# Turning a third of the first step's pair products on VectorE, spreading W0 through HBM, and reordering gathers and G2

## The chip, the cores and the metric

One Trainium2 chip; the program runs on all 8 cores, which lie on two dies (cores 0 to 3 and 4 to 7). Each core takes 64 of the 512 batch rows and holds all weights; the cores exchange nothing. The metric is the device time of the slowest core in microseconds (us), the median of several runs. The engines are named PE (TensorE), PEld (its weight loads), DVE (VectorE), ACT (ScalarE), POOL (GpSimd) and SP (SyncE, which here only issues DMAs).

## What is computed

Embeddings of 32 fields are gathered, go through three layers of a compressed interaction network (each multiplies the running feature maps with the embeddings, pair by pair, and mixes the pairs with a weight matrix), and the sums over the 64 embedding columns feed a small tower.

```python
e = stack([tbl_f[ids[:, f]] for f in range(32)], axis=1)      # 512 x 32 x 64
h, outs = e, []
for i, (W, b) in enumerate([(W0, b0), (W1, b1), (W2, b2)]):     # 128 outputs each
    Wr = W.reshape(128, h.shape[1], 32)
    nxt = einsum('bjk,bzk,ojz->bok', h, e, Wr) + b[None, :, None]
    h, o = (nxt[:, :64], nxt[:, 64:]) if i < 2 else (h, nxt)
    outs.append(o)
z = sum(concatenate(outs, axis=1), axis=2)
h = relu(concatenate([z, dense_ctx], 1) @ W_top1 + b_top1)
y = relu(h @ W_top2 + b_top2) @ W_top3
```

## The kernel before

All arithmetic is FP32. The 64 rows of a core are worked in four **steps** of 16 samples (8 tiles of two samples; `STEPS`, `TILES`). For a step n:

- POOL gathers the embedding rows into `E` with indirect DMAs, two for each half v of the 32 fields (`lookups`, L302). PE turns each half (`x_transposes`, L342) and ACT copies it to `X_fields` (`x_evac` counts the halves and steps copied).
- DVE multiplies the symmetric pairs of fields: four products of 144 columns for each of the 8 tiles (`pairs`, L765), 576 columns in all, which have to be turned so that pairs lie on partitions before W0 can mix them. This happens in two ways. In **step 0** PE turns them in ten `units` (L354, 4 transposes each), ACT copies each unit to `PT` (L639, counted by `unit_evac`), and PE multiplies each of five chunks of 128 pairs with `W0T` into one PSUM bank, `H_BANK` (`h_matmuls`, L363; the fifth chunk has 64 pairs). In **steps 1 to 3** DVE turns them in 32x32 blocks (`turn_part`, L789, counted by `pt_ready`) as 18 columns of 32 pairs, in four parts of 4, 5, 4 and 5 columns, and PE multiplies them with `W0R` in row tiles of 32, one PSUM bank for each row tile (`h_later`, L390). `W0R` is W0 laid out for these row tiles; SP makes it from `W0T` with 16 DMAs from SBUF to SBUF (L265), on marks set by ACT's copies.
- H goes through ACT (`h_copy` L644, `h_later_copy` L658), is turned by PE (L374, L402), lands in `H_T` (`ht_ready`), and PE forms `T` from it and the untransposed products, tile by tile (`t_matmuls`, L424 and L426), which ACT copies out (`t_copy`, L242, `t_copied`).
- From `T` and `W1d` PE forms `G2`: `g2_whole` (L453) and `g2_mirrored` (L490), with `b1` added by L473; a matmul of zeros (`g2_opening`, L434) first opens the bank of the upper half.

PE's program is one written order: step 0's prologue, then the T of step 0 interleaved with the four parts of `h_later(1)`, then for n = 1 to 3 `g2_whole(n-1)`, the turning of H(n), `t_matmuls(n)` and `g2_mirrored(n-1)`, and at the end the last G2 and the tower. Two kinds of filler keep PE at work early: 13 matmuls of zeros at the start and 5 + 2 behind the first two turns of `E` (`WAKING`, `STAYING_AWAKE`, L507). SP issues the later loads in one order, each on a mark (`piece`, L257); `W1d` comes in eight pieces. Sums over the 64 columns are taken by DVE from `PT` (`first_sums`, `later_sums`), folded by PE at the end (`FOLDED`, L562), joined by ACT (L718) and multiplied by `W0z` (L571).

## Time and profile before

| | us |
|---|---|
| median of 3 runs | 107.94 (106.99 to 109.14) |
| the profiled execution | 108.48 |
| its span on the slowest core (core 5) | 106.7 |
| spans of cores 0 to 3 | 104.0, 103.7, 104.1, 103.8 |
| spans of cores 4 to 7 | 105.8, 106.7, 105.6, 104.7 |
| PE busy on core 5 | 98.7 (93%) |
| DVE, ACT, POOL busy on core 5 | 64.4, 42.8, 26.9 |

The span runs from the first to the last instruction of a core; the 1.8 us between 106.7 and 108.48 lie around it. A busy share is an average over the whole span: the prologue of the first 23 us has other limits than the rest.

### The profile page before, as it was taken

To read this page: it belongs to the slowest core of one execution; us is meant where nothing else is said; L and a number is where in the kernel's file an instruction comes from. 1 tells how busy PE (TensorE), PEld (TensorE's weight loads), DVE (VectorE), ACT (ScalarE), POOL (GpSimd) and SP (SyncE) were. 2 spreads that over 40 slices of the span, in tenths; PEclk is the share of its full clock that TensorE was granted. 3 is DMA by queue.
4 is the path that set the end of the run, shared out by engine and by line. 5 is a ranking of instruction groups with operands and counts; after the bars stand their busy time and mean duration, and the time that the engine had idled before them with its cause. 6 is when DMAs were issued, how large, how long until landed. Compare 5 with 4: busy or idle time off the path is not lost.

```text
span 106.7 us, 4193 instructions; the slowest of 8 cores (103.7 to 106.7 us)
## 1 busy us (share of the span) xinstructions
PE 98.7 (93%) x1938; PEld 70.9 (66%) x1938; DVE 64.4 (60%) x70; ACT 42.8 (40%) x86; POOL 26.9 (25%) x34
## 2 busy tenths in 40 slices
PE   5986799579999999999999999999999999999981
PEld 2333446124455787778879678878877789999770
DVE  1046932999996099999999999999900000101121
ACT  4011745344456602679340467403077761101030
POOL 0778887560045108401400000210000040000000
PEclk9999999995999999999999999999999999999999
DMA  2610344258824000314340111455220000000000
GB/s 28 138 26 12 70 87 86 65 110 135 194 49 115 12 6 0 68 52 91 114 100 4 55 50 56 106 159 126 61 48 0 6 0 6 0 6 6 0 0 0
DMA packets 6421, 5.99 MB, mean 56 GB/s; under 512 B 1523, under 2 KB 5876, under 8 KB 6404
## 3 DMA queue, kind: packets, MB, share of 16 engines
q1 hardware_dynamic: 5892, 5.21, 20.0%
q0 software_dynamic: 512, 0.53, 3.9%
q8 instruction: 15, 0.25, 1.0%
q14 instruction: 2, 0.02, 0.1%
HBM read 5.07 MB, written 0.00 MB: 48 GB/s over the span
## 4 chain that ended last, share of the span: by engine, by line
PE 83%; DMA 4%; ACT 4%; POOL 3%; issue 2%; DVE 2%; ACTq 0%; DVEq 0%
PE psum L424 16%; PE psum L453 15%; PE psum L490 13%; PE psum L390 13%; PE psum L354 5%; PE psum L363 4%; POOL E L302 3%; PE psum L402 2%; DMA E<-table,row_ids 2%; PE psum L601 2%; PE psum L473 2%; PE psum L578 2%; DMA lookup<-ids_and_starts 2%; DVE products L765 1%; ACT H_sb L658 1%
## 5 line engine op out<-in xcount | busy, mean ns | idle before, releaser
L242 ACT COPY T_sb<-psum 128x640 f32<-128x640 f32 x32 | 21.3, 736 | 23.9 <-PE psum L426 23.9
L765 DVE TENSOR_TENSOR products<-X 128x1152 f32<-128x1152 f32 x16 | 21.2, 1344 | 9.6 <-issue 5.0
L302 POOL DMA_INDIRECT E<-table,row_ids x16 | 19.5, 1222 | 20.8 <-DVE sums L812 8.8
L424 PE MATMUL psum<-products,H_T 64*64 64x304 f32 x128 | 20.1, 440 | 0.1
L426 PE MATMUL psum<-products,H_T 64*64 64x304 f32 x128 | 20.1, 441 | 0.0
L453 PE MATMUL psum<-T_sb,W1d 128*64 128x144 f32 x256 | 17.4, 289 | 0.0
L453 PEld LDWEIGHTS psum<-T_sb,W1d 128*64 128x64 f32 x256 | 15.3, 137 | 1.8 <-issue 1.7
L490 PEld LDWEIGHTS psum<-T_sb,W1d 64*64 64x64 f32 x704 | 15.4, 134 | 1.6 <-issue 0.2
L789 DVE STREAM_TRANSPOSE PT<-products 128x1024 f32<-128x1024 f32 (+1 forms) x12 | 16.1, 1360 | 0.0
L490 PE MATMUL psum<-T_sb,W1d 64*64 64x112 f32 (+6 forms) x704 | 15.9, 238 | 0.0
L819 DVE TENSOR_REDUCE sums_later<-PT 128x32 f32<-128x1024 f32 (+1 forms) x12 | 15.3, 1337 | 0.0
L390 PE MATMUL psum<-PT,W0R 32*64 32x256 f32 x432 | 13.9, 387 | 0.0
L424 PEld LDWEIGHTS psum<-products,H_T 64*64 64x64 f32 x128 | 8.7, 138 | 6.1 <-issue 1.9
L390 PEld LDWEIGHTS psum<-PT,W0R 32*64 32x64 f32 x432 | 9.6, 135 | 4.2 <-issue 2.5
L329 POOL TENSOR_TENSOR G_sb<-G_sb,G_part 128x256 f32<-128x256 f32 x3 | 2.2, 734 | 34.2 <-ACT G_part L674 34.2
L426 PEld LDWEIGHTS psum<-products,H_T 64*64 64x64 f32 x128 | 8.7, 138 | 0.1
L827 DVE COPY G_wrapped<-psum 128x128 f32<-128x128 f32 x1 | 0.3, 291 | 13.5 <-PE psum L453 13.5
L639 ACT COPY PT<-psum 128x512 f32<-128x512 f32 (+1 forms) x10 | 5.4, 586 | 5.4 <-PE psum L354 3.8
L501 PE MATMUL psum<-zeros 128*128 128x512 bf16 x13 | 5.7, 628 | 1.2 <-DVE zeros L741 1.2
L363 PE MATMUL psum<-PT,W0T 128*64 128x512 f32 (+1 forms) x20 | 5.4, 617 | 1.3 <-ACT PT L639 1.3
L658 ACT ACTIVATE H_sb<-psum,half_b 128x512 f32<-128x512 f32 x6 | 3.8, 684 | 7.0 <-PE psum L390 7.0
L354 PEld LDWEIGHTS psum<-ident,products 128*128 128x128 f32 (+1 forms) x40 | 4.3, 136 | 3.4 <-issue 1.6
(79 smaller groups left out, 79.7 us busy)
## 6 DMA issues: line engine op xcount, KB each, us to landing
W1d<-w1d SPq DMA_DIRECT2D x8, 128.0 KB
W2c<-w2c SPq DMA_DIRECT2D x8, 128.0 KB, 2.6
W0R<-W0T SPq DMA_DIRECT2D x16, 40.0 KB
W1h<-w1h SPq DMA_DIRECT2D x4, 128.0 KB, 2.6
Wt<-wt SPq DMA_DIRECT2D x4, 128.0 KB
E<-table,row_ids POOLq DMA_INDIRECT x16, 3.6
Wt_z<-wt_z SPq DMA_DIRECT2D x1, 256.0 KB
W0T<-w_pairs SPq DMA_DIRECT2D x1, 160.0 KB
```

Source lines behind the costliest of these rows:

```text
L242: return copy(T_slots[:, :, first:first + 2], t_bank(n, i).rearrange("p h c -> p c h"))
L302: nc.gpsimd.indirect_dma_start(out=E[:, n, v, K * h:K * h + K], out_offset=None, in_=table, in_offset=bass.IndirectOffsetOnAxis(ap=row_ids ...
L354: last = nc.tensor.transpose(bank[:, P * i:P * i + P], pairs, ident[:, :])
L363: last = mm(H_BANK[C * quad:C * quad + C], W0T[rows, chunk, :], PT[rows, chunk, 4 * quad:4 * quad + 4, :].rearrange("p t k -> p (t k)"), s ...
L390: last = mm(H_LATER[out, q], W0R[r, j % Q, j // Q, :], pt_later(n)[r, j].rearrange("p t r -> p (t r)"), start=(j < 2), stop=(j >= COLUMNS ...
L424: mm(out[0:C, HF:SLOTS], weights, products[r, n % 2, t, CROSSES:PRODUCTS], start=True, stop=True, tile_position=(C * h, 0))
L426: last = mm(out[C:P, 0:HF + PAIRS], weights, products[r, n % 2, t, 0:HF + PAIRS], start=True, stop=True, tile_position=(C * h, C))
L453: last = mm(whole[C * v:C * v + C, smp * k:smp * (k + DIAGONALS)], W1d[:, HF * v + k, :], T[:, row:row + HF * (DIAGONALS - 1) + 1:HF, :], ...
L490: last = mm(out[C * served:C * served + C, smp * z:smp * (z + count)], W1d[half, HF * served + k, :], T[half, at:at - (HF - 1) * (count - ...
L765: return tt(products[:, n % 2, :, first:first + HALF_PAIRS].rearrange("p t (d z) -> p t d z", z=HF), z, y, ALU.mult)
L789: nc.vector.transpose(pt_later(n)[:, j0:j1].rearrange("p j t r -> p t j r"), products[:, n % 2, :, SQUARES + 32 * j0:SQUARES + 32 * j1] .r ...
L819: nc.vector.reduce_sum(sums_later[:, columns, TILES * (n - 1):TILES * n], pt_later(n)[:, columns], axis=mybir.AxisListType.X).then_inc(sum ...
```

## The change

Step 0's products are split: chunks 0 to 2 (columns 0 to 11 of 32 pairs) go the old way, by PE and ACT; columns 12 to 17 (a third) are turned by DVE, in two transposes of three columns right behind the four products of step 0, and PE multiplies them with `W0R` in row tiles (`h_squares`). So that both kinds can add into the same sums, H of step 0 now lies in four PSUM banks (`H_FIRST`, one for each block of 32 columns), and each of the three chunks of W0 is multiplied in eight matmuls of 128 columns instead of two of 512. `W0R` is needed earlier: SP writes the joined W0 to HBM in one DMA (`w0_sum`), waits for it, and reads it back in eight, the last two chunks first. The halves of step 1's fields are turned at two places and copied one by one. The marks of `W1d` and of the gathers of steps 2 and 3 are later ones, since the old ones no longer exist. `g2_opening` is gone (the b1 matmul opens the bank); the first step's G2 starts with 6 rows of fields instead of 4; the two fillers behind the second turn of `E` are gone. The sums of the third turned by DVE go through `FOLDED`, which grows from 120 to 160 columns, and ACT joins them with four copies instead of two.

```diff
-CHUNKS = 5
+CHUNKS, FIRST_CHUNKS = 5, 3
-NU = CHUNKS * QUADS
+NU = FIRST_CHUNKS * QUADS
...
+FIRST_COLUMNS = (4 * FIRST_CHUNKS, 15, COLUMNS)
...
-WAKING, STAYING_AWAKE = 13, (5, 2)
+WAKING, STAYING_AWAKE = 13, (5, 0)
...
-        sums_later = sb("sums_later", [P, CHUNKS * Q, LATER * TILES])
+        sums_later = sb("sums_later", [P, CHUNKS * Q, STEPS * TILES])
...
+        w0_sum = nc.dram_tensor("w0_sum", [P, CHUNKS * C], FP32, kind="Internal").ap()
...
-        H_BANK = psum[:, 2, :]
+        H_FIRST = psum[:, 0:Q, 0:4 * 32]
...
@@ -257,16 +263,18 @@
                 sp.dma_start(out[:, cols * i:cols * (i + 1)], in_[:, cols * i:cols * (i + 1)]).then_inc(landed, 16)
 
 
-            for r, mark in enumerate(((x_evac, 2), (unit_evac, 1), (unit_evac, 2), (unit_evac, 4))):
-                sp.wait_ge(*mark)
-                if r == 0:
-                    sp.wait_ge(w0_ready, 1)
-                for q in range(Q):
-                    sp.dma_start(W0R[32 * r:32 * r + 32, q], W0T[32 * q:32 * q + 32, :, :]).then_inc(w0r_in, 16)
-
-            piece((unit_evac, 5), b1_sb[:, :], b1_rows, b1_in)
-            for i, mark in enumerate(((unit_evac, 6), (unit_evac, 7), (unit_evac, 8), (unit_evac, 9),
-                                      (unit_evac, 10), (h_evac, 1), (t_copied, 1), (pt_ready, 2))):
+
+            sp.wait_ge(w0_ready, 1)
+            sp.dma_start(w0_sum, W0T[:, :, :].rearrange("p b o -> p (b o)")).then_inc(w0_out, 16)
+            sp.wait_ge(w0_out, 16)
+            w0_quadrants = w0_sum.rearrange("(q i) (b o) -> i q b o", q=Q, o=C)
+            for chunks, landed in ((slice(FIRST_CHUNKS, CHUNKS), w0r_last_in), (slice(0, FIRST_CHUNKS), w0r_in)):
+                for r in range(Q):
+                    sp.dma_start(W0R[32 * r:32 * r + 32, :, chunks], w0_quadrants[:, :, chunks]).then_inc(landed, 16)
+
+            piece((x_evac, 3), b1_sb[:, :], b1_rows, b1_in)
+            for i, mark in enumerate(((x_evac, 4), (h_evac, 1), (ht_ready, 1), (t_copied, 1),
+                                      (pt_ready, 1), (t_copied, 3), (pt_ready, 2), (t_copied, 5))):
                 piece(mark, W1d[:, :, :].rearrange("p z o -> p (z o)"), w1d, w1d_in, 8, i)
             piece((sums_ready, 2), W0z[:, :, :].rearrange("p b o -> p (b o)"), w0z_pairs, w0z_in)
...
-                pool.wait_ge(x_evac, 2 if n == 0 else n + 2)
+                pool.wait_ge(x_evac, 2 if n == 0 else n + 3)
...
-            lookups(2, marks=((unit_evac, 4), (unit_evac, 6), (unit_evac, 8), (unit_evac, 10)))
+            lookups(2, marks=((ht_ready, 2), (t_copied, 2), (t_copied, 3), (t_copied, 5)))
             field_copies(1)
-            lookups(3, marks=((sums_ready, 1), (sums_ready, 3), (sums_ready, 5), (ht_ready, 4)))
+            lookups(3, marks=((sums_ready, 4), (h_evac, 4), (ht_ready, 3), (ht_ready, 4)))
...
-                first, last_chunk = chunk == 0, chunk == CHUNKS - 1
+                if chunk == 0:
+                    pe.wait_ge(x_evac, 2)
                 pe.wait_ge(unit_evac, QUADS * (chunk + 1))
-                rows = slice(0, CHUNK_ROWS[chunk])
-                for quad in range(QUADS):
-                    last = mm(H_BANK[C * quad:C * quad + C], W0T[rows, chunk, :],
-                              PT[rows, chunk, 4 * quad:4 * quad + 4, :].rearrange("p t k -> p (t k)"),
-                              start=first, stop=last_chunk, tile_position=(0, C * quad))
-                if last_chunk:
+                for q in range(Q):
+                    for quad in range(QUADS):
+                        mm(H_FIRST[C * quad:C * quad + C, q], W0T[:, chunk, :],
+                           PT[:, chunk, 4 * quad:4 * quad + 4, 32 * q:32 * q + 32],
+                           start=(chunk == 0), stop=False, tile_position=(0, C * quad))
+
+            def h_squares(part):
+
+                if part == 0:
+                    pe.wait_ge(w0r_last_in, 16 * Q)
+                pe.wait_ge(first_turned, part + 1)
+                for j in range(FIRST_COLUMNS[part], FIRST_COLUMNS[part + 1]):
+                    for quad in range(QUADS):
+                        for q in range(Q):
+                            r = slice(32 * q, 32 * q + 32)
+                            last = mm(H_FIRST[C * quad:C * quad + C, q], W0R[r, j % Q, j // Q, :],
+                                      pt_later(0)[r, j, 4 * quad:4 * quad + 4].rearrange("p t r -> p (t r)"),
+                                      start=False, stop=(j == COLUMNS - 1), tile_position=(32 * q, C * quad))
+                if part == 1:
                     last.then_inc(h_ready, 1)
...
-                        pe.wait_ge(x_evac, 3)
+                        pe.wait_ge(h_evac, 2)
+                        pe.wait_ge(x_evac, 4)
...
-            def g2_opening(n):
-                whole, high_rows = g2_banks(n)
-                if 1 <= n < STEPS - 1:
-                    pe.wait_ge(g2_copied, n)
-                mm(high_rows, zeros[:, 0:P], zeros[:, 0:HF * SMP], start=True, stop=False, skip_group_check=True)
-
...
-                               start=False, stop=False, tile_position=(C * h, C * v), skip_group_check=True)
+                               start=(h == 1), stop=False, tile_position=(C * h, C * v), skip_group_check=True)
...
@@ -518,15 +536,14 @@
             units(0, 4)
             pe.wait_ge(w0_ready, 1)
             h_matmuls(0)
-            units(4, 6)
+            units(4, NU)
+            pe.wait_ge(unit_evac, 4)
+            x_transposes(1, 0, X_HALVES[1][0]).then_inc(x_tr, 1)
             h_matmuls(1)
-            units(6, 8)
-            pe.wait_ge(x_evac, 1)
-            later_fields(1)
             h_matmuls(2)
-            units(8, NU)
-            h_matmuls(3)
-            h_matmuls(4)
+            h_squares(0)
+            x_transposes(1, 1, X_HALVES[1][1]).then_inc(x_tr, 1)
+            h_squares(1)
             h_transposes()
...
-                g2_whole(n - 1, 0, 4)
+
+                ahead = 6 if n == 1 else 4
+                g2_whole(n - 1, 0, ahead)
                 if n == 1:
                     later_fields(2)
-                g2_opening(n - 1)
                 h_turned(n)
-                g2_whole(n - 1, 4, HF)
+                g2_whole(n - 1, ahead, HF)
...
-            g2_opening(3)
             g2_whole(3, 0, 6)
...
-                    nc.scalar.activation(H_sb[:, 2 * half:2 * half + 2, :].rearrange("p t k -> p (t k)"),
-                                         H_BANK[:, 2 * P * half:2 * P * (half + 1)], ACT.Identity,
-                                         bias=small[:, B0:B0 + 1]).then_inc(h_evac, 1)
+                    nc.scalar.activation(H_sb[:, 2 * half:2 * half + 2, :].rearrange("p t (q r) -> p q t r", q=Q),
+                                         H_FIRST[:, :, C * half:C * half + C].rearrange("p q (t r) -> p q t r", t=2),
+                                         ACT.Identity, bias=small[:, B0:B0 + 1]).then_inc(h_evac, 1)
...
+            def x_half_copy(n, v):
+                act.wait_ge(x_tr, 2 * n + v + 1)
+                x = X_fields[:, TILES * n:TILES * n + TILES, v]
+                fields = X_HALVES[n][v].rearrange("p (t f) -> p t f", f=HF)
+                copy(x[:, :, 0:HF], fields)
+                copy(x[:, :, HF:ROUND], fields[:, :, 0:ROUND - HF]).then_inc(x_evac, 1)
+
+            x_half_copy(0, 0)
+            x_half_copy(0, 1)
+            unit_copies(0, NU)
+            x_half_copy(1, 0)
+            x_half_copy(1, 1)
...
-                copy(sums[:, :, SMP:B].rearrange("p c (s h) -> p c s h", h=2)[:, :, :, h],
-                     FOLDED[:, h].rearrange("p (c s) -> p c s", c=CHUNKS)).then_inc(sums_joined, 1)
+                joined = sums[:, :, :].rearrange("p c (s h) -> p c s h", h=2)[:, :, :, h]
+                folded = FOLDED[:, h].rearrange("p (c s) -> p c s", c=CHUNKS)
+                copy(joined[:, FIRST_CHUNKS:, 0:TILES], folded[:, FIRST_CHUNKS:, 0:TILES])
+                copy(joined[:, :, TILES:], folded[:, :, TILES:]).then_inc(sums_joined, 1)
...
+            nc.vector.memset(sums_later[:, 0:FIRST_COLUMNS[0], 0:TILES], 0.0)
...
                     ht_add(n - 1)
+                if n == 1:
+                    dve.wait_ge(x_evac, 4)
                 times_part(1)
...
-                for i in range(CHUNKS):
+                for i in range(FIRST_CHUNKS):
                     dve.wait_ge(unit_evac, QUADS * (i + 1))
-                    rows = slice(0, CHUNK_ROWS[i])
-                    nc.vector.reduce_sum(sums[rows, i, 0:SMP], PT[rows, i].rearrange("p t (h k) -> p (t h) k", h=2),
+                    nc.vector.reduce_sum(sums[:, i, 0:SMP], PT[:, i].rearrange("p t (h k) -> p (t h) k", h=2),
+                                         axis=mybir.AxisListType.X).then_inc(sums_ready, 1)
+                for part in range(2):
+                    columns = slice(FIRST_COLUMNS[part], FIRST_COLUMNS[part + 1])
+                    nc.vector.reduce_sum(sums_later[:, columns, 0:TILES], pt_later(0)[:, columns],
                                          axis=mybir.AxisListType.X).then_inc(sums_ready, 1)
...
+            for part in range(2):
+                dve.wait_ge(products_ready, PARTS)
+                j0, j1 = FIRST_COLUMNS[part:part + 2]
+                nc.vector.transpose(pt_later(0)[:, j0:j1].rearrange("p j t r -> p t j r"),
+                                    products[:, 0, :, SQUARES + 32 * j0:SQUARES + 32 * j1]
+                                    .rearrange("p t (j i) -> p t j i", i=32)).then_inc(first_turned, 1)
             products_and_turns(1)
             first_sums()
             products_and_turns(2)
```

In the listings of the order, a row is a line, an operation, what it writes and reads, the shape, a count, and the semaphores it waits for. PE before, from the turning of step 1's fields (`rows_in2`, `rows_in3`) to the end of H of step 0:

```order
L342 MATMUL psum<-ident,E 128x128 [waits rows_in2,x_evac]
L342 MATMUL psum<-ident,E 128x128 [waits rows_in3]
L363 MATMUL psum<-PT,W0T 64x512 [waits unit_evac]
L363 MATMUL psum<-PT,W0T 64x512
L354 MATMUL psum<-ident,products 64x128 [waits unit_evac,products_ready]
L354 MATMUL psum<-ident,products 64x128 x3
L354 MATMUL psum<-ident,products 64x128 [waits unit_evac,products_ready]
L354 MATMUL psum<-ident,products 64x128 x3
L363 MATMUL psum<-PT,W0T 64x512 [waits unit_evac]
L363 MATMUL psum<-PT,W0T 64x512
L363 MATMUL psum<-PT,W0T 64x512 [waits unit_evac]
L363 MATMUL psum<-PT,W0T 64x512
```

PE now, at the same place (L350 is the turning of `E`, L372 `h_matmuls`, L385 `h_squares`):

```order
L350 MATMUL psum<-ident,E 128x128 [waits rows_in2,unit_evac]
L372 MATMUL psum<-PT,W0T 64x128 [waits unit_evac]
L372 MATMUL psum<-PT,W0T 64x128 x7
L372 MATMUL psum<-PT,W0T 64x128 [waits unit_evac]
L372 MATMUL psum<-PT,W0T 64x128 x7
L385 MATMUL psum<-PT,W0R 64x128 [waits first_turned,w0r_last_in]
L385 MATMUL psum<-PT,W0R 64x128 x23
L350 MATMUL psum<-ident,E 128x128 [waits rows_in3]
L385 MATMUL psum<-PT,W0R 64x128 [waits first_turned]
L385 MATMUL psum<-PT,W0R 64x128 x23
```

Four units and two chunks have gone from PE's queue; two groups of 24 small matmuls have come, and the second half of step 1's fields is turned between them.

DVE before, from step 0's products (the first two rows) to the sums of step 0:

```order
L765 TENSOR_TENSOR products<-X 128x8x144 [waits x_evac] x2
L765 TENSOR_TENSOR products<-X 128x8x144 x2
L765 TENSOR_TENSOR products<-X 128x8x144 [waits x_evac]
L765 TENSOR_TENSOR products<-X 128x8x144
L789 STREAM_TRANSPOSE PT<-products 128x8x4x32 [waits products_ready]
```

DVE now, at the same place (L875 turns step 0's third, L812 the parts of step 1):

```order
L788 TENSOR_TENSOR products<-X 128x8x144 [waits x_evac] x2
L788 TENSOR_TENSOR products<-X 128x8x144 x2
L875 STREAM_TRANSPOSE PT<-products 128x8x3x32 [waits products_ready] x2
L788 TENSOR_TENSOR products<-X 128x8x144 [waits x_evac] x2
L812 STREAM_TRANSPOSE PT<-products 128x8x4x32 [waits products_ready]
```

Two transposes stand ahead of step 1's products, and each of the first two products of step 1 waits for its own half of the fields.

SP before, behind the first five loads:

```order
L265 DMA W0R<-W0T 32x320 [waits w0_ready,x_evac]
L265 DMA W0R<-W0T 32x320 x3
L265 DMA W0R<-W0T 32x320 [waits unit_evac]
L265 DMA W0R<-W0T 32x320 x3
L265 DMA W0R<-W0T 32x320 [waits unit_evac]
```

SP now, at the same place:

```order
L268 DMA w_sum<-W0T 128x320 [waits w0_ready]
L273 DMA W0R<-w_sum 32x4x128 [waits w0_out]
L273 DMA W0R<-w_sum 32x4x128 x3
L273 DMA W0R<-w_sum 32x4x192 x4
L263 DMA b_sb<-b_rows 128x64 [waits x_evac]
```

Sixteen copies that waited on ACT's progress have become one write and eight reads that wait for nothing but W0 and the write.

## Rows read from the trace of the kernel before

**Rows 1.** Cores: the span and mean granted clock of two cores.
```profile
core 0: 104.0 us, clock 1.000
...
core 5: 106.7 us, clock 0.984
```

**Rows 2.** Chain of core 0, 7 to 40 us: start, duration, engine, written tile, line.
```profile
13.11 1.01 PE psum L363 x4
14.11 1.02 PE psum L354 x8
...
17.17 0.22 PE psum L342 x2
...
19.39 2.04 PE psum L363 x8
...
23.00 0.44 PE psum L424
...
24.25 1.05 PE psum L390 x32
...
32.81 1.13 PE psum L453 x16
```

**Rows 3.** Timeline of core 0's DVE: start, duration, line, operation, shapes, count [idle before].
```profile
5.69 0.49 DVE L749 TENSOR_TENSOR W0T<-W0T,W_swapped 128x320 f32<-128x320 f32 x1 [2.83 <-DMA W_swapped<-w_swapped]
...
10.60 3.90 DVE L765 TENSOR_TENSOR products<-X 128x1152 f32<-128x1152 f32 x3 [1.26 <-ACT X L694]
18.32 2.63 DVE L765 TENSOR_TENSOR products<-X 128x1152 f32<-128x1152 f32 x2 [3.83 <-ACT X L633]
20.87 1.24 DVE L789 STREAM_TRANSPOSE PT<-products 128x1024 f32<-128x1024 f32 x1
...
23.27 1.50 DVE L789 STREAM_TRANSPOSE PT<-products 128x1280 f32<-128x1280 f32 x1
...
28.48 5.67 DVE L812 TENSOR_REDUCE sums<-PT 128x16 f32<-128x1024 f32 x5
```

**Rows 4.** Chain of core 5, whole span: the T stage's start, a G2 stretch.
```profile
24.11 0.74 PE psum L424
...
93.18 1.69 PE psum L490 x102
```

**Rows 5.** Stretches: busy of PE, PEld, DVE, ACT, POOL; clock; DMA (cores 0, 5, 5).
```profile
8.60:12.00 3.40, 1.64 (x12) 1.19 (x11) 2.14 (x3) 1.32 (x4) 2.79 (x3) 1.00 0.15 28
...
23.60:27.00 3.40, 3.34 (x35) 1.51 (x42) 3.40 (x4) 1.99 (x4) 0.00 (x0) 0.52 0.96 143
...
24.10:35.70 11.60, 11.59 (x214) 5.96 (x216) 9.77 (x9) 5.78 (x9) 2.85 (x3) 0.87 0.54 113
```

**Rows 6.** ACT's timeline: core 5's last unit copies; core 0's joining of sums.
```profile
20.33 1.06 ACT L639 COPY PT<-psum 64x512 f32<-64x512 f32 x2 [2.39 <-PE psum L354]
...
84.01 0.47 ACT L718 COPY sums<-psum 128x120 f32<-128x120 f32 x2
```

**Rows 7.** PE's timeline of core 0 near the end: the opening, the z0 matmuls.
```profile
82.78 0.28 PE L434 MATMUL psum<-zeros 128*128 128x256 bf16 x1
...
84.62 0.90 PE L571 MATMUL psum<-sums,W0z 128*64 128x64 f32 x10
```

**Rows 8.** DMA of core 0: issues, KB each, median us to landing.
```profile
W1d<-w1d SPq DMA_DIRECT2D x8, 128.0 KB, 4.3
W2c<-w2c SPq DMA_DIRECT2D x8, 128.0 KB, 2.6
...
E<-table,row_ids POOLq DMA_INDIRECT x16, 2.7
W0T<-w_pairs SPq DMA_DIRECT2D x1, 160.0 KB, 3.4
```

**Rows 9.** Core 0: SP's W0R issues (min/median/max ns), POOL's last gather of step 1.
```profile
L265 SPq DMA_DIRECT2D W0R<-W0T x16: 586/591/602, 10.6 to 20.1; - x16
...
13.07 0.97 POOL L302 DMA_INDIRECT E<-table,row_ids  x1 [0.30 <-issue]
```

## What the change should do to the time

> **What bounds the kernel now.** I read the cores first: the slowest, core 5, takes 106.7 us and core 0 takes 104.0, at granted clocks of 0.984 and 1.000 [rows 1]. So two things are to be explained: the 104.0 that an undisturbed core needs, and the 2.7 that the slowest one adds. Next the chain of waits of core 0 [rows 2]. From 13.11 until 21.43 it stays on PE without a break: chunks of H at 1.01 us and pairs of units at 1.02 us in turn. It then goes through ACT and the turning of H and comes to the first T matmul at 23.00, which is 1.57 after H was complete. The stretch of T and `h_later(1)` runs from 23.00 to 32.81, and PE goes on from there to the end. PE's own order is the bound, and only what shortens PE's row, or the 1.57 gap, shortens the kernel.
>
> The excess of core 5 has two parts. Its T starts at 24.11 and not at 23.00 [rows 2, 4], since ACT copied the last units only from 20.33 on, after 2.39 us idle [rows 6]. And its granted clock is 0.52 from 23.6 to 27.0 [rows 5], that is, at 1.2 GHz and not 2.4 for nearly all of that stretch, so the T stage lasts 11.6 there (24.10 to 35.70 [rows 5]) and 9.81 on core 0: 1.8 more. The fall came behind the end of the prologue, where PE had waited for ACT.
>
> **The change, part by part, on core 0's clock.** *H of step 0.* The 8.32 us from 13.11 to 21.43 hold five chunks (5.05), three pairs of units (3.03) and the turning of step 1's fields (0.22). Left are three chunks, one pair of units, two turnings of half the fields (0.22 each, since each now stands alone between other shapes) and the new `h_squares`.
> A chunk becomes 16 records of 128 columns in place of 4 of 512; the columns are the same, so I keep 1.01.
> Each `h_squares` is 24 matmuls, 48 records. By the G2 stretch, 1.69 us for 102 records [rows 4], or 16.6 ns each, that is 0.80 us. By `h_later`, 1.05 us for 32 records [rows 2], or 33 ns, it is 1.58; those have 256 columns, these 128, and G2's have 16 to 112. I take 0.85, nearer the first, and keep 0.80 and 1.58 as ends.
> The sum is 3.03 + 1.02 + 0.44 + 1.70 = 6.19 us, and H is complete at 19.30, not 21.43: **2.13 earlier** (0.7 to 2.3 by the ends).
>
> The Trainium skill, in "TensorE: Matmul & The Clock Gate", section "Wait — 56ns, not 53.3ns?", says that matmuls never start closer than about 25 ns however few columns they have. By that the 96 records would take 2.4 us, an estimate from that page, and the gain would be 1.4 in place of 2.13; G2's 16.6 ns [rows 4] speaks against it where several tiles of the array work side by side, as here.
>
> *What has to be there in time.* DVE's fourth product ends at 14.50 [rows 3]. A transpose of 1024 elements takes 1.24 and one of 1280 takes 1.50 [rows 3], so one of 768 takes some 0.98; the two are done at 15.5 and 16.5. PE comes to them at 17.3 and 18.4, so DVE's added 2 us are hidden by PE's chunks. If that cover were gone, each us would show.
> W0R: the joined W0 is ready at 6.2 [rows 3]. A write to HBM of this size is not in the trace; I bound it by W0T's 3.4 us [rows 8] above and by nothing below. Four issues at 0.59 [rows 9] and a landing of 2.6 to 4.3 [rows 8] follow: at the latest 6.2 + 3.4 + 2.4 + 4.3 = 16.3. Needed at 17.3: hidden, by 1.0 or more. The other four are issued by 15 and land by 19.3, before `h_later(1)` at about 22.
> The second half of step 1's fields: its last gather starts at 13.07 [rows 9] and lands 2.7 later [rows 8], at 15.8; PE wants it at about 18.2.
>
> *T of step 0* then starts 1.57 after 19.30, at 20.87, and if nothing else is late lasts 9.81 again, to 30.68. DVE is the one to watch. From the second product of step 1 (19.60) to the last turned part (28.48) it takes 8.88 [rows 3]. The second product now waits for the second half of the fields, copied at about 18.95, so DVE's parts are done at 21.4, 24.1, 26.5 and 27.8. PE comes to them at about 22.1, 24.3, 26.9 and 29.2. The slack is 0.7, 0.2, 0.4 and 1.4: DVE follows closely but does not bound. Its end moves by only 0.65 where PE's start moves by 2.13.
>
> *W1d's last piece* waits for the fifth copy of T, at about 27.2. Landing takes 2.6 for pieces that are issued apart, as these now are, and 4.3 for eight in a row [rows 8]: 29.8 to 31.5, against 30.68 when G2 begins. I take 29.8, at no cost, and keep 0.8 for the range.
>
> *Gathers of step 2* end on the same mark; 27.2 and about 1 us of issue and 2.7 of landing give 30.9, and PE wants them behind 24 records of `g2_whole`, at about 32.3.
>
> *The opening of G2* costs PE 0.21 us each. The first lies in a wait for ACT and gives nothing. Two are worth 0.42. The last stands ahead of z0 (PE at 84.61, ACT's sums done at 84.48 [rows 6, 7]). ACT now joins the sums with four copies: two of about 0.1 more, so z0 starts 0.15 later than before in spite of the opening. Together **0.27 saved**.
>
> Filler behind the second turn of `E`: removing it brings the first units forward, but PE then waits for the second product as before, which ends at 11.9 (10.60 and a third of 3.90 [rows 3]). No gain.
>
> **Sum.** An undisturbed core gains 2.13 + 0.27 = 2.4 and ends near 101.6. For the slowest core there is the excess of 2.7. The sparse stretch at 20 to 23 us becomes shorter and fewer ACT copies stand in the chain, but a delayed ACT copy now meets less slack, so I keep half of it, 1.35: 106.7 - 2.4 - 1.35 = 102.95 of span. With the 1.8 around it that is 104.7 in the place of 108.48. The profiled execution was 0.54 above the median of the runs shown, so the forecast is **104.2 us**.
>
> **Rivals.**
> 1. *The clock falls early instead.* Without the filler, PE has from 8.6 to 13.1 only transposes and waits: in 8.6 to 12.0 core 0 was busy 1.64 of 3.40 us [rows 5], and part of that was the filler that goes. It is a sparse stretch, as the one ahead of the fall on core 5 was. If one core falls to 1.2 GHz in the prologue, it loses up to the 1.8 that core 5 lost: 106.0. Against it: no core's clock fell there in the profile. Chance 0.20.
> 2. *Both disturbances vanish:* the slowest core comes near core 0, 104.2 - 1.35 = 102.8. For it: the chunks and units that waited for ACT are fewer. Chance 0.15.
> 3. *DVE and gathers bound the T stage.* W0R's 0.64 MB now pass at the same time as the gathers of step 1. If the last one lands 2.4 + 1 us later than counted, both PE (which turns these fields ahead of the second `h_squares`) and DVE are 1 us late: 105.2. For it: DVE's slack of 0.2. Chance 0.08.
> 4. *The small matmuls cost what `h_later`'s do*, 33 ns a record [rows 2]: `h_squares` takes 3.17 and not 1.70, so 1.47 more, 105.7. For it: the same line-up of 32-row tiles; against it: half the columns. Chance 0.07.
> 5. *Slower: the way by HBM is late.* `h_squares` stands in PE's order and everything waits behind it. From a landing of the first four reads at 17.3 on, each us costs one; at 19.7 the 2.4 are gone, and at 23.2 the time is 110.1, 2% above before. For it: a write and a read in series, and no row has such a write; against it: every row's landing is 4.3 or less. Chance 0.05.
>
> The Trainium skill, in "DMA: Bandwidth & Descriptors", section "Anatomy of one DMA — SWDGE (gpsimd) path", puts about 2 us of fixed time on a DMA, most of it the receipt of the write, heaviest where the target is HBM; no row here shows such a write of this size.
>
> **How the numbers follow.** The forecast has 0.45, with 103.0 to 105.7 as its own range (2.13 from 0.7 to 2.3, W1d 0.8, the excess kept from none to all). Two per cent is about what a measurement of this kernel can tell from no change; the bounds are 105.8 and 110.1. Faster: most of the forecast (0.40), rival 2 (0.15), part of rivals 3 (0.05) and 4 (0.04) make 0.64. The same: the rest of these (0.05, 0.03 and 0.03), and most of rival 1 (0.18), 0.29. Slower: rival 5 (0.05) and the rest of 1 (0.02), 0.07. The range for 8 in 10 goes from under rival 2 to above rival 1: 102.0 to 106.6.
>
> **What would show it.** On a core whose clock stays at 2.4 GHz: each `h_squares` near 0.85 us; H complete near 19.3 and the first T near 20.9; `h_squares` waiting for no DMA; the T stage 9.8 long with no wait for DVE above 0.3; G2 of step 0 beginning near 30.7 without a wait for W1d; z0 waiting for ACT by some 0.3. The forecast is wrong if PE idles ahead of `h_squares`, if its records take 33 ns, or if the granted clock falls between 9 and 16 us.

## The result, and the profile after the change

The changed kernel takes 106.56 us (median of 16 runs, 105.85 to 107.31), the kernel before 108.47 in the 16 runs beside it. By the medians that is 1.9 us faster, where the forecast, 104.2 in place of 107.94, was 3.7. Ratios here and below are of undisturbed executions alone, since in some executions of either kernel the cores of a die run slower by some per cent, and counts of cores below leave out those with a mean clock under 0.95. The ratio is 0.988, with an interval from 0.985 to 0.991, or 1.3 us. So the change makes the kernel faster, but by less than 2 per cent, which the prediction counts as "the same" (0.29); between a third and a half of the forecast gain is there.

First the cores of the changed kernel: span and mean granted clock.

```profile
core 0: 101.9 us, clock 1.000
...
core 4: 104.5 us, clock 1.000
...
core 6: 105.0 us, clock 0.984
...
die 0 (median of its cores): 102.3 us, clock 1.000
die 1 (median of its cores): 104.1 us, clock 0.992
```

Core 0 fell from 104.0 [rows 1] to 101.9, so by 2.1. But the slowest core, now core 6, stands 3.1 above it, where it was 2.7. The forecast had 1.35 here. So there are two questions: did the prologue do what was worked out for it (core 0), and what does core 6 lose?

The chain of waits of core 0, from the second pair of units to G2 of step 0 (start, duration, engine, tile, line):

```profile
11.93 1.09 PE psum L362 x8
13.03 1.02 PE psum L372 x16
14.05 1.02 PE psum L362 x8
...
15.18 1.90 PE psum L372 x32
17.08 0.92 PE psum L385 x47
18.00 0.26 PE psum L350
18.26 0.93 PE psum L385 x47
...
19.81 0.80 PE psum L396 x4
...
20.76 0.44 PE psum L447
...
30.57 0.06 issue
30.63 1.69 PE psum L470 x24
```

This is the counterpart of [rows 2]. Three chunks (L372), the last pair of units (L362), then the two `h_squares` (L385) at 0.92 and 0.93, with the turning of the second half of the fields between them. H is complete at 19.19 where 19.30 was forecast, and nothing on the way waits for a DMA. G2 begins at 30.63, where 30.68 was forecast.

The same chain of core 6:

```profile
11.05 0.99 issue
12.04 1.97 PE psum L362 x8
14.01 1.65 PE psum L372 x16
15.66 1.02 PE psum L362 x8
...
16.79 1.90 PE psum L372 x32
...
22.36 0.44 PE psum L447
...
32.45 1.02 issue
33.47 1.69 PE psum L470 x24
```

Two places differ. The second pair of units takes 1.97 in place of 1.09 and the first chunk 1.65 in place of 1.02, so H and T are 1.60 late (the first T is at 22.36, on core 0 at 20.76). And G2 waits 1.02 us before it starts. Together G2 is 2.84 late, of the 3.1 at the end. That ACT's last T copies are not what G2 waits for is seen on core 4, where they end at 31.04 and G2 starts at 32.29.

The stretches of core 6 say what the first place is (length, then busy time of PE, PEld, DVE, ACT and POOL; granted clock; DMA share; GB/s):

```profile
8.20:11.60 3.40, 1.20 (x9) 0.97 (x9) 1.70 (x2) 1.33 (x4) 2.70 (x3) 1.00 0.62 106
11.80:15.20 3.40, 3.16 (x20) 2.83 (x22) 3.37 (x4) 1.17 (x2) 2.80 (x4) 0.51 0.55 131
23.60:27.00 3.40, 3.40 (x90) 2.00 (x88) 3.40 (x4) 1.39 (x3) 2.27 (x2) 1.00 0.56 78
```

From 11.8 to 15.2 the granted clock is 0.51, so at 1.2 GHz, not 2.4. Ahead of it PE had been busy for 1.20 of 3.40 us; but core 0 had 1.37 in the same stretch and kept its clock, so a sparse stretch does not tell by itself which core falls. At 23.6 to 27.0, where core 5 ran at half clock before [rows 5], the clock is full. The same early fall is on cores 2 (12.2 to 15.6) and 7 (10.1 to 13.5). It is no accident of one execution: in the 16 runs 39 of 128 spans of a core had a mean clock between 0.95 and 0.99 (one or two such stretches). I call that a fall below. Those spans were 104.07 on average, the others 102.95. Every run had at least one, and in 10 of the 16 the slowest core was one of them.

Yet the slowest of the cores without a fall took 104.3 on average, where the slowest of all took 104.8: the falls make at most some 0.5 us of the time, and most of the excess is on cores whose clock stays. Core 4 shows it: without a fall it is 2.6 behind core 0 at its end. The chain of core 4:

```profile
24.66 1.76 PE psum L412 x40
...
47.30 4.64 PE psum L412 x144
```

These two stretches of `h_later` (L412) take 1.45 and 4.07 on core 0, so 0.3 and 0.6 less. Core 4 also begins T 0.4 later, waits 1.00 ahead of G2 and loses another 0.3 at the next turning of H.

The second place, the wait ahead of G2, in PE's timeline of core 4, and the wait for ACT ahead of z0 in that of core 0, which answers to [rows 7]:

```profile
32.29 1.69 PE L470 MATMUL psum<-T_sb,W1d 128*64 128x144 f32 x24 [1.00 <-issue]
...
82.52 0.90 PE L588 MATMUL psum<-sums,W0z 128*64 128x64 f32 x10 [0.23 <-ACT sums L741]
```

The wait of 1.00 ahead of L470 is put down to "issue" since the profile shows no releaser. What L470 of step 0 waits for besides T is W1d and b1, and W1d's last piece was issued at 28 us on this core. The DMA rows of core 0 answer to [rows 8]:

```profile
W1d<-w1d SPq DMA_DIRECT2D x8, 128.0 KB, 3.3
...
W0R<-w_sum SPq DMA_DIRECT2D x4, 64.0 KB, 2.2
w_sum<-W0T SPq DMA_DIRECT2D x1, 160.0 KB, 1.8
```

The way by HBM is short: 1.8 for the write and 2.2 for the reads that `h_squares` needs.

### The profile page after: what moved, and what is told of

It reads as the page before. It is cut to its first block, busy times and chain, and to the rows that moved or that the text cites. A ratio compares the mean times of both kernels' runs of the same rounds, so it can differ in the third digit from the quotient of the medians.

```text
span 105.0 us, 4390 instructions; the slowest of 8 cores (101.8 to 105.0 us)
## 1 busy us (share of the span) xinstructions
PE 95.1 (91%) x2040; PEld 72.4 (69%) x2040; DVE 65.8 (63%) x73; ACT 41.3 (39%) x86; POOL 25.4 (24%) x34
## 4 chain that ended last, share of the span: by engine, by line
PE 81%; issue 5%; DMA 4%; ACT 4%; POOL 3%; DVE 1%; DVEq 0%; ACTq 0%
PE psum L447 15%; PE psum L470 15%; PE psum L412 13%; PE psum L508 12%; PE psum L362 4%; PE psum L372 3%; POOL E L310 3%; PE psum L424 3%; DMA E<-table,row_ids 2%; PE psum L618 2%; PE psum L491 2%; PE psum L595 2%; PE psum L385 2%; DMA lookup<-ids_and_starts 2%; PE psum L350 1%
## 5 line engine op out<-in xcount | busy, mean ns | idle before, releaser
L310 POOL DMA_INDIRECT E<-table,row_ids x16 | 18.0, 1123 | 21.2 <-ACT H_T L668 8.0
L447 PE MATMUL psum<-products,H_T 64*64 64x304 f32 x128 | 19.0, 421 | 0.1
L449 PE MATMUL psum<-products,H_T 64*64 64x304 f32 x128 | 19.0, 422 | 0.0
L470 PE MATMUL psum<-T_sb,W1d 128*64 128x144 f32 x256 | 17.4, 289 | 1.0 <-issue 1.0
L470 PEld LDWEIGHTS psum<-T_sb,W1d 128*64 128x64 f32 x256 | 15.3, 137 | 3.0 <-issue 3.0
L812 DVE STREAM_TRANSPOSE PT<-products 128x1024 f32<-128x1024 f32 (+1 forms) x12 | 16.1, 1357 | 0.0
L412 PE MATMUL psum<-PT,W0R 32*64 32x256 f32 x432 | 13.8, 380 | 0.0
L447 PEld LDWEIGHTS psum<-products,H_T 64*64 64x64 f32 x128 | 8.3, 133 | 6.0 <-issue 1.6
L412 PEld LDWEIGHTS psum<-PT,W0R 32*64 32x64 f32 x432 | 9.6, 131 | 3.6 <-issue 1.9
L449 PEld LDWEIGHTS psum<-products,H_T 64*64 64x64 f32 x128 | 8.3, 133 | 0.0
L519 PE MATMUL psum<-zeros 128*128 128x512 bf16 x13 | 4.9, 553 | 1.2 <-DVE zeros L763 1.2
L711 ACT COPY X<-psum 128x128 f32<-128x128 f32 x4 | 1.1, 270 | 10.1 <-PE psum L350 10.1
L362 PE MATMUL psum<-ident,products 128*128 128x128 f32 x24 | 4.1, 327 | 1.0 <-issue 1.0
L859 DVE TENSOR_TENSOR G_sb<-psum,G_part 128x128 f32<-128x128 f32 x2 | 0.5, 286 | 7.1 <-ACT G_part L691 7.1
```

The costliest lines, as they stand in the source:

```text
L310: nc.gpsimd.indirect_dma_start(out=E[:, n, v, K * h:K * h + K], out_offset=None, in_=table, in_offset=bass.IndirectOffsetOnAxis(ap=row_ids ...
L362: last = nc.tensor.transpose(bank[:, P * i:P * i + P], pairs, ident[:, :])
L412: last = mm(H_LATER[out, q], W0R[r, j % Q, j // Q, :], pt_later(n)[r, j].rearrange("p t r -> p (t r)"), start=(j < 2), stop=(j >= COLUMNS ...
L447: mm(out[0:C, HF:SLOTS], weights, products[r, n % 2, t, CROSSES:PRODUCTS], start=True, stop=True, tile_position=(C * h, 0))
L449: last = mm(out[C:P, 0:HF + PAIRS], weights, products[r, n % 2, t, 0:HF + PAIRS], start=True, stop=True, tile_position=(C * h, C))
L470: last = mm(whole[C * v:C * v + C, smp * k:smp * (k + DIAGONALS)], W1d[:, HF * v + k, :], T[:, row:row + HF * (DIAGONALS - 1) + 1:HF, :], ...
```

## The experiments

Eighteen runs were made, in groups of two to four on one chip. The chips differ, so each kernel is compared by its ratio to the kernel before on its own chip, and by counted falls. Three theories: **A**, the removed filler let the clock fall; **B**, W1d's last piece holds G2; **C**, the way by HBM crosses the gathers of step 0 and makes PE idle longer.

### Each suspect alone, and the filler taken from the kernel before

```diff
 e1: the filler back
-WAKING, STAYING_AWAKE = 13, (5, 0)
+WAKING, STAYING_AWAKE = 13, (5, 2)
 e2: earlier marks of W1d and b1 (e3: e1 and e2)
-piece((x_evac, 3), b1_sb[:, :], b1_rows, b1_in)
+piece((unit_evac, 6), b1_sb[:, :], b1_rows, b1_in)
-((x_evac, 4), (h_evac, 1), (ht_ready, 1), (t_copied, 1), (pt_ready, 1), (t_copied, 3), (pt_ready, 2), (t_copied, 5))
+((x_evac, 3), (x_evac, 4), (h_evac, 1), (ht_ready, 1), (t_copied, 1), (pt_ready, 1), (t_copied, 2), (t_copied, 3))
 e4: the kernel before without the filler
-WAKING, STAYING_AWAKE = 13, (5, 2)
+WAKING, STAYING_AWAKE = 13, (5, 0)
```

> The kernel after with the two filler matmuls behind the second transposition of the fields put back. Theory A (the filler held the clock): no core's granted clock falls to half between 10 and 15.5 us, where cores 2, 6 and 7 fell in the profiled run; over the 16 runs of the kernel after 39 of 128 core-spans had a mean clock under 0.99 and were 1.1 to 1.5 us longer than the same core's others. The slowest core then is one that only waits for W1d or a gather, about 104.0, so the time is about 105.7 instead of 106.6. Rival (the fall has another cause, such as the wait for the gather or DVE's second product): as many falls and 106.5. Second rival: the fall only moves to 23.4 to 27.0, where it was before, and the time stays at 106.3 or above.

> The kernel after with b1 and the eight pieces of W1d asked for at earlier marks, the last at the third T copy instead of the fifth, some 2 to 3 us earlier. Theory B (W1d's last piece holds G2 of step 0 on die 1): the waits of 0.36 to 1.02 us ahead of L470 on cores 4 to 7 are gone, die 1's median falls by 0.4 to 0.8, the time is about 106.0; the clock still falls on some cores. Rival (the pieces only crowd the gathers of step 1 or the reads of W0R): the wait moves to the transposition of the second half of step 1's fields or to L385, and the time stays at 106.5 or grows.

> Both edits, filler and earlier W1d. If theories A and B are both right and their places lie one behind the other on the same cores, the gains add: about 105.1, with no clock fall ahead of 16 us and no wait over 0.1 ahead of L470. If one of them is only cover for the other, the time is that of the better one alone, 105.7 to 106.0.

> The kernel before with only the two filler matmuls taken out. Theory A: the granted clock falls to half on some cores between 9 and 15 us here too, and the time goes from 108.4 to about 109.3 (1.0 to 1.4 on the cores that fall). Rival (the fall after the change comes from the rest of the change, the missing units and the new waits): no early fall and 108.4.

| kernel | ratio to before | interval | falls |
|---|---|---|---|
| e1, filler | 0.993 | 0.986 to 1.001 | 28 of 86 |
| e2, W1d early | 0.992 | 0.987 to 0.998 | 50 of 96 |
| e3, both | 0.988 | 0.980 to 0.995 | 16 of 64 |
| e4, before without filler | 0.997 | 0.991 to 1.004 | 21 of 90 |
| before, same chip | | | 35 of 204 |

The intervals overlap, so no time follows from this group. The counts say more: with early W1d, falls drop from 52 to 25 in 100 when the filler is back. In the kernel before, the filler did little: 23 against 17 in 100. So A is right in part, but not as I put it. No edit alone ended the falls, and e1's profile still has them on cores 0 and 3 at 10.7 and on core 7 at 8.9. On B: all eight cores of e1 wait ahead of L470, 0.22 to 1.51 us, and none of e2 and e3. What these runs brought up was theory C: the second half of step 0's fields was turned at 9.2 to 9.7 us in e4, and at 10.0 to 10.9 in e1 to e3, which have the write and the reads by HBM.

### The reads of W0R later, and combinations

```diff
 e5: the reads of W0R wait
-for chunks, landed in ((slice(FIRST_CHUNKS, CHUNKS), w0r_last_in), (slice(0, FIRST_CHUNKS), w0r_in)):
+for chunks, landed, mark in ((slice(FIRST_CHUNKS, CHUNKS), w0r_last_in, (x_evac, 2)),
+                             (slice(0, FIRST_CHUNKS), w0r_in, (x_evac, 3))):
+    sp.wait_ge(*mark)
 e6: e5 and
-WAKING, STAYING_AWAKE = 13, (5, 0)
+WAKING, STAYING_AWAKE = 13, (5, 2)
-((x_evac, 4), (h_evac, 1), (ht_ready, 1), (t_copied, 1), (pt_ready, 1), (t_copied, 3), (pt_ready, 2), (t_copied, 5))
+((x_evac, 4), (x_evac, 4), (h_evac, 1), (ht_ready, 1), (t_copied, 1), (pt_ready, 1), (t_copied, 2), (t_copied, 3))
 e7: e6 with more filler
-WAKING, STAYING_AWAKE = 13, (5, 2)
+WAKING, STAYING_AWAKE = 13, (9, 2)
-units(0, 4)
+units(0, 2)
+for i in range(3):
+    mm(psum[:, 2 + i % 2, :], zeros[:, 0:P], zeros[:, :], start=True, stop=True)
+units(2, 4)
```

> The changed kernel as it is, beside the three that follow on the same chip, since two chips gave different times. In the run of the kernel before without its filler the second half of step 0's fields was transposed at 9.2 to 9.7 us, in the three runs with the HBM way on that chip at 10.0 to 10.9. Theory C (the write and the reads of W0 by way of HBM, 6.0 to about 14 us, lie across the gathers of step 0 and hold them up): 9.9 to 10.9 here too, if this chip is of the kind of the second one; 9.2 to 9.9 if it is of the kind of the first. Theory A (only the filler): 9.2 to 9.9 on any chip.

> The changed kernel with the eight reads of W0R behind marks: the four of the last chunks after step 0's fields are copied (about 10.3), the other four after the first half of step 1's (about 16). Theory C: the second half of step 0's fields is transposed 0.3 to 0.8 earlier than in the changed kernel beside it, fewer cores' clocks fall, and the time is 0.5 to 1.0 shorter. Theory A (the filler alone decides the falls): no earlier transposition, as many falls, the same time within 0.3. Rival against the edit: the reads now crowd step 1's gathers and land after 17.1, so that L385 or the transposition at 15 waits, and the time is up to 1 us longer.

> The late reads with the two fillers and the earlier W1d. Theory C with A and B: on top of the late reads alone, fewer falls (the two fillers with earlier W1d had 16 of 64 against 50 of 96 without) and no wait ahead of L470 on the slower die: 0.5 to 0.8 less than the late reads alone. Rival (each is cover for the other): the time of the late reads alone within 0.3.

> As the run before it, with nine fillers instead of five behind the first half of step 0's fields and three more between the first and the second pair of units, where TensorE waits 0.99 us for VectorE. Each filler takes 0.25 us (five in 1.24), so they end before what TensorE waits for. If the falls come from TensorE's idling between 8 and 12 us: at most one core-run in ten falls, and the median is 0.3 to 0.6 shorter than that of the run before it. If not: as many falls and the same time; and where the rows land early the nine cost up to 0.3.

| kernel | ratio to before | interval | falls |
|---|---|---|---|
| e0, the changed kernel | 0.987 | 0.980 to 0.994 | 12 of 48 |
| e5, late reads | 0.985 | 0.978 to 0.991 | 9 of 46 |
| e6, late reads, filler, W1d | 0.975 | 0.969 to 0.980 | 0 of 46 |
| e7, e6 with more filler | 0.976 | 0.966 to 0.987 | 3 of 52 |

Late reads alone moved nothing: the second half of the fields is turned at 9.71 (median of the cores) in e5 and at 9.75 in e0. But all three edits together, e6, give 2.5% in place of 1.3%, and no fall. More filler than that brings nothing.

### Each of the three edits taken from e6

```diff
 e8: e6 and
-WAKING, STAYING_AWAKE = 13, (5, 2)
+WAKING, STAYING_AWAKE = 13, (5, 0)
 e9: e6 and
-((x_evac, 4), (x_evac, 4), (h_evac, 1), (ht_ready, 1), (t_copied, 1), (pt_ready, 1), (t_copied, 2), (t_copied, 3))
+((x_evac, 4), (h_evac, 1), (ht_ready, 1), (t_copied, 1), (pt_ready, 1), (t_copied, 3), (pt_ready, 2), (t_copied, 5))
 e10: e6 and
-    sp.wait_ge(*mark)
```

> Late reads of W0R and earlier W1d, without the two fillers: one of three edits taken from the version that had all three (105.6, no core-run of 46 with a clock under 0.99, where the changed kernel beside it had 12 of 48 and 107.2). Theory A (the fillers hold the clock): some 20 in 100 core-runs fall again, each 1.1 to 1.5 longer, and the time is 0.6 to 1.0 above that of the run with all three beside it. Rival (the late reads do it, by the rows that land earlier): under 5 in 100, and the same time within 0.3.

> Late reads and fillers, with W1d at the changed kernel's marks. Theory B (W1d's last piece holds G2 of step 0 on one die): waits of 0.3 to 1.0 ahead of L470 on the four cores of the slower die are back, no clock falls, and the time is 0.4 to 0.8 above that of the run with all three. Rival (those waits are only cover for what comes after them): the waits are back and the time is the same within 0.2.

> Fillers and earlier W1d, with the reads of W0R as early as in the changed kernel. Theory C (the HBM way holds up the gathers of step 0): the second half of step 0's fields is transposed 0.2 to 0.8 later, the longer idling of TensorE lets some clocks fall though the fillers are there, and the time is 0.4 to 1.0 above that of the run with all three. Rival (only the fillers matter): transposed at the same time, no falls, the same time within 0.3.

> Late reads, fillers and earlier W1d again, as the standard of the three runs beside it. Expected as before: a core-run in twenty or fewer with a fallen clock, 105.6, and 0.971 to 0.978 of the kernel before; the prediction's sum without half-clock stretches but with one die's slower landing gives 104.7 less 0.27 and so on, 104.2, and should still lie below it by about 1, since the undisturbed cores end at 102 to 103.8 rather than at 101.6.

| kernel | ratio to before | interval | falls |
|---|---|---|---|
| e11, all three (e6 again) | 0.981 | 0.976 to 0.986 | 19 of 90 |
| e8, without the filler | 0.984 | 0.977 to 0.991 | 19 of 48 |
| e9, W1d at the changed kernel's marks | 0.996 | 0.991 to 1.000 | 15 of 88 |
| e10, reads early | 0.986 | 0.980 to 0.992 | 9 of 48 |

Only e9 stands apart from e11, by 1.5% in the ratios; the medians of the executions behind these, 107.82 and 106.78, are 1.0 us apart. PE's timeline of e9, G2 of step 0 on cores 0 and 4:

```profile
32.04 1.69 PE L472 MATMUL psum<-T_sb,W1d 128*64 128x144 f32 x24 [0.89 <-issue]
...
31.70 1.69 PE L472 MATMUL psum<-T_sb,W1d 128*64 128x144 f32 x24 [0.97 <-issue]
```

and of e11, on the same cores:

```profile
31.05 1.69 PE L472 MATMUL psum<-T_sb,W1d 128*64 128x144 f32 x24
...
31.04 1.69 PE L472 MATMUL psum<-T_sb,W1d 128*64 128x144 f32 x24
```

All eight cores of e9 wait, 0.51 to 1.10 us, about what the medians differ by. None of e11 does. The two kernels differ in the marks of W1d alone, so B is shown, and the "issue" of the profile is W1d's landing. The filler again halves the falls (40 to 21 in 100), yet the intervals of e8 and e11 overlap. In e10 the second half of the fields is turned at 10.5 (median of the cores), in e11 at 10.1, so here the early reads did cost 0.4 at that place, which e5 had not shown; the times don't tell it. My expectation of e11, that a fall would be rare, missed: on this chip it had 21 in 100 where e6 had none.

### The write by HBM behind the gathers, more filler, and the kernel before with nine

```diff
 e12, e12b: e10 and
 sp.wait_ge(w0_ready, 1)
+sp.wait_ge(rows_in[1], 32)
 sp.dma_start(w0_sum, W0T[:, :, :].rearrange("p b o -> p (b o)")).then_inc(w0_out, 16)
 e13: e12 with the filler of e7; e14, on the kernel before:
-WAKING, STAYING_AWAKE = 13, (5, 2)
+WAKING, STAYING_AWAKE = 13, (9, 2)
```

> Fillers and earlier W1d, and the write of W0 to HBM behind the landing of step 0's second gathers (about 9.5), the reads right behind the write. Theory C (write and reads hold up step 0's gathers): the second half of step 0's fields is transposed at 9.3 to 9.7, as in the kernel before, against 9.7 to 10.5 in the changed kernel beside it; W0R's last chunks land by 16.5, ahead of the 17.1 at which L385 needs them. Time 0.3 to 0.8 below the changed kernel by the gathers, and 0.4 to 1.0 more by W1d. Rival: the gathers land no earlier (their lateness is the chip's), or L385 waits for W0R: no gain beyond that of W1d.

> The same with nine fillers for five behind the first half of step 0's fields and three between the first two pairs of units. Theory A (idling of TensorE between 8 and 12 us lets the clock fall): under 8 in 100 core-runs fall, against some 20 with two fillers, and the time is 0.3 to 0.6 lower. Rival (the falls are drawn by something else): as many falls and the same time within 0.2.

> The kernel before with nine fillers instead of five. Theory A: fewer falls than its 17 in 100, 0.2 to 0.5 less than the kernel before. Rival (its falls lie at 23.4 to 27.0, behind the prologue, where this filler doesn't reach): as many falls, the same time.

> The changed kernel once more as the standard of this chip: 25 to 40 in 100 core-runs fall, waits of 0.3 to 1.0 ahead of L470 on one die, 0.985 to 0.99 of the kernel before.

| kernel | ratio to before | interval | falls |
|---|---|---|---|
| e12, HBM behind the gathers | 0.979 | 0.973 to 0.985 | 5 of 48 |
| e13, with more filler | 0.980 | 0.973 to 0.987 | 6 of 48 |
| e14, before, nine fillers | 1.009 | 1.002 to 1.016 | 9 of 48 |
| e15, the changed kernel | 0.990 | 0.984 to 0.997 | 28 of 54 |

PE's timeline of e12, the second half of step 0's fields on cores 4 and 5:

```profile
9.32 0.33 PE L351 MATMUL psum<-ident,E 128*128 128x128 f32 x1 [0.33 <-DMA E<-table,row_ids]
...
9.32 0.33 PE L351 MATMUL psum<-ident,E 128*128 128x128 f32 x1 [0.15 <-DMA E<-table,row_ids]
```

and of the changed kernel on the same chip:

```profile
10.04 0.33 PE L350 MATMUL psum<-ident,E 128*128 128x128 f32 x1 [0.89 <-DMA E<-table,row_ids]
...
10.21 0.33 PE L350 MATMUL psum<-ident,E 128*128 128x128 f32 x1 [1.19 <-DMA E<-table,row_ids]
```

Over the eight cores the median is 9.34 against 10.18, so 0.84 earlier, and PE's wait for the gather shrinks with it. The two further profiles with the write behind the gathers, e12b and e16 below, have 9.48 and 9.42: theory C holds for the landing. Its size is less sure: e0 and e15, the same kernel and both on chip 5 of the record, have 9.75 and 10.18. Late reads alone had given 0.04 in e5 and 0.4 between e10 and e11, so most of it should be the write, but no two runs on one chip differ in the write alone. The later reads are close behind their use: on one core each of e12b and e16 `h_squares` waits for them, 0.31 and 0.15. For the time it is not separated: e12 differs from e15 by the filler and W1d as well, and B alone was worth 1.0 to 1.5%.

Falls go from 52 in 100 in e15, more than I expected there, to 10 in e12, by filler, W1d and write together. More filler in e13 brought neither fewer falls nor time, against my expectation. And the nine fillers made the kernel before slower, by 0.9%. PE's timeline of e14 on core 0:

```profile
7.70 0.30 PE L342 MATMUL psum<-ident,E 128*128 128x128 f32 x1 [1.79 <-DMA E<-table,row_ids]
7.83 2.11 PE L507 MATMUL psum<-zeros 128*128 128x512 bf16 x9
9.78 0.27 PE L342 MATMUL psum<-ident,E 128*128 128x128 f32 x1
```

The first half of the rows comes late here, the second half is there before the fillers end, and its turning at 9.78 follows them without a wait. But it is no later than in the kernel before (9.82 on core 0; the medians of the eight cores are 9.46 and 9.48), so this profile does not show what the 0.9% are; their cause is open. Falls stay (9 of 48, on core 3 of the profiled run at 24.5 to 27.9).

### z0 behind two more steps of the last G2

```diff
 e16: e12 and
-g2_whole(3, 0, 6)
+g2_whole(3, 0, 8)
...
-g2_whole(3, 6, HF)
+g2_whole(3, 8, HF)
```

> The version with fillers, earlier W1d and the way by HBM behind the gathers, and two more k of the last G2 ahead of z0 (8 for 6, of 0.27 each by 1.62 for 6). If the wait ahead of L588 is what the joining copies cost, it is gone on all cores and each core ends 0.2 earlier than in the run beside it: 106.0 where that has 106.2, a difference that only the traces can show. Rival: the next wait on the same chain (z1's copy, the tower's weights) takes it up and the ends stay.

> The version with fillers, earlier W1d and the way by HBM behind the gathers once more: 106.2, 0.975 to 0.982 of the kernel before, a wait of 0.23 ahead of L588 on all cores, about one core-run in ten with a fallen clock, and the second half of step 0's fields transposed at 9.3 to 9.7 wherever the first half did not come late.

PE's timeline of e12b, z0 on cores 0 and 4:

```profile
82.58 0.90 PE L589 MATMUL psum<-sums,W0z 128*64 128x64 f32 x10 [0.23 <-ACT sums L742]
...
83.58 0.90 PE L589 MATMUL psum<-sums,W0z 128*64 128x64 f32 x10 [0.23 <-ACT sums L742]
```

and of e16, on the same cores:

```profile
83.05 0.88 PE L589 MATMUL psum<-sums,W0z 128*64 128x64 f32 x10
...
82.50 0.88 PE L589 MATMUL psum<-sums,W0z 128*64 128x64 f32 x10
```

The wait of 0.23 to 0.24 is gone on all eight cores. From its first T to its end core 0 takes 81.3 in e16 and 81.6 in e12b. e16 is at 0.976 (0.969 to 0.982) with 3 falls in 48, e12b at 0.980 (0.973 to 0.987) with 6 in 48. The two intervals overlap, but e16 lies wholly below the changed kernel's 0.985 to 0.991 and is the fastest version with the write behind the gathers.

## Why the prediction was right and wrong

*The prologue: right.* H complete at 19.19 (forecast 19.30), first T at 20.76 (20.87), T stage 9.87 long (9.81), G2 at 30.63 (30.68). The two terms that were bounds came out near the value taken: `h_squares` 0.92 and 0.93 where 0.85 was taken between 0.80 and 1.58, that is 19.6 ns a record (0.92 over 47). The Trainium skill's floor of about 25 ns between matmul starts, in "TensorE: Matmul & The Clock Gate", section "Wait — 56ns, not 53.3ns?", would have made 1.18 of the 47, an estimate; the measurement decides, and it lies under the floor where eight tiles of the array are in use. Rival 4 is out.

*Way by HBM, in time for `h_squares`: right.* Nothing waits at L385 on any core. Rival 5 is out. What I did not ask is what the write meets: it lies on the gathers of step 0 (e12 against e15: 0.84 later). The prediction set the gathers of step 1 beside it and not those of step 0.

*Openings and joining copies, "0.27 saved": wrong, nothing was saved.* At the first T of step 1 core 0 was 2.11 ahead of before, at its last instruction 2.10. The joining copies cost 0.23 ahead of z0, near what was said; the two openings in the middle gave 0.06 or 0.07 each in place of 0.21, since the turning of H behind them takes 1.02 now and took 0.87 behind the opening. So an undisturbed core gains 2.1, not 2.4.

*"W1d's last piece: I take 29.8, at no cost": wrong.* It held G2 on one whole die: by 0.36 to 1.02 on cores 4 to 7 (0.34 on core 1). The mis-sized term is the landing: 2.6 was taken, out of 2.6 to 4.3. The last issues were, on cores 0 and 4:

```profile
L263 SPq DMA_DIRECT2D W1d<-w1d x8: 328/340/2183, 18.7 to 27.2; - x8
...
L263 SPq DMA_DIRECT2D W1d<-w1d x8: 327/328/432, 19.1 to 27.9; - x8
```

PE was ready for G2 3.4 after that on either core (30.57 and 31.29), and so on all eight. On cores 0, 2 and 3 the piece was there by then; on cores 1 and 4 to 7 G2 began 3.7 to 4.4 after the issue. ACT's third T copy began some 1.1 us late on cores 4 to 7, which made their T stage longer (10.09 in place of 9.81 on core 6) and moved the mark as much, but that is not the cause. In e9 it was late on core 0 and not on core 4, and both waited:

```profile
25.22 1.36 ACT L248 COPY T_sb<-psum 128x640 f32<-128x640 f32 x2 [2.03 <-PE psum L451]
...
23.96 1.36 ACT L248 COPY T_sb<-psum 128x640 f32<-128x640 f32 x2 [0.89 <-PE psum L451]
```

Why the landing is longer on some cores, no run shows. By e9 against e11 the late mark is worth 1.0 to 1.5%. The upper end of 31.5 was right, the value taken was not.

*"I keep half of it, 1.35": wrong, and the step that failed most.* The excess of the slowest core is 3.1. The late fall at 23.6 did vanish, as rival 2 wants it, but the fall came back at 10 to 16: rival 1, at 0.20, with its place and with its price on a core (1.60 on core 6, 1.8 said). I had read the sparse stretch rightly and then counted the filler's removal as "No gain" without a price of its own. But the fall is the smaller part of the miss: core 4 ended at 104.5 without one, so the fall on core 6 makes 0.5 of the 3.1. The step also failed because the cores that kept their clock did not come near core 0: W1d's wait, the late gather and the longer `h_later` make core 4's 2.6. Pooled over all runs, 157 of 420 core-spans of the changed prologue fell without the filler, 87 of 422 with it, and 14 of 144 with the write behind the gathers as well; the kernel before has 108 of 634. The filler bears on it, by two pairs on one chip each (52 to 25 and 40 to 21 in 100), and does not end it. That the write does is not shown: on the chip where e12 had 5 of 48, e6 had none of 46 with the write ahead of the gathers, and the changed kernel itself had 12 of 48 one time (e0) and 28 of 54 the other (e15). The chips behind these groups differ, so the pooled shares are no more than a guide.

*The sum.* On the profiled execution 104.7 was forecast and 106.8 measured. Of the 2.1, 0.3 is the undisturbed core and 1.75 the excess: 3.1 where 1.35 was kept. Of the 0.54 that the forecast then took off, since the profiled execution stood above the median of before, 0.24 was right: 106.8 stands so far above the 106.56 of 16 runs. The other 0.30 came from a median of only three runs, 107.94; over 16 it is 108.47, that of the profiled execution.

*Still open.* On single cores ACT begins a copy of the units up to 2.8 us late, without a fallen clock. ACT's timeline of core 1 in e13:

```profile
12.21 0.59 ACT L660 COPY PT<-psum 128x512 f32<-128x512 f32 x1 [1.94 <-PE psum L363]
15.62 1.56 ACT L660 COPY PT<-psum 128x512 f32<-128x512 f32 x3 [2.83 <-remote]
```

The units it copies were turned by 12.8, and H waits for it: that core is the slowest of its run. The kernel before had the like on core 5 [rows 6]. No run here was made for its cause.

## What to carry to other kernels

A transfer that is moved to a later mark needs slack for the slowest landing that the rows show, 4.3 here, and not for the fastest: one core of eight that waits can set the time. Where the end is set by the slowest of eight cores, forecast the excess of the slowest core with the same care as the sum on a calm one: each filler, write or mark that a change moves is a term of it, and so is what slows the cores whose clock stays. And a transfer that is early enough for its reader can still be too early for what else is in flight.

## What the runs showed of the hardware

A write of 160 KB to HBM took 1.8 us from issue to landing on core 0, less than the loads of the same size in the same profile (2.2 to 3.2). The Trainium skill, in "DMA: Bandwidth & Descriptors", section "Anatomy of one DMA — SWDGE (gpsimd) path", puts about 2 us of fixed time on a DMA issued by GpSimd and calls the receipt from HBM the heaviest; this write, issued by SyncE, took less than that in all. What it cost was not its own time but, with the reads behind it, the later landing of the gathers beside it (10.18 against 9.34).

The fall of the granted clock to 0.5 came on no core in particular: of 128 spans of one kernel 39 had it, 4 to 6 of the 16 on each core, at about 1.1 us each (104.07 against 102.95), and every one of the 16 runs held at least one. One execution with its profile can't tell how often; the clocks of all cores in all runs can.
